# Spectral layers on one core: two H tiles behind the first product, one W tile between the inverses

## What was changed

The H transform ends two tiles earlier (`LATE_B` are tiles 25 and 26); these two follow the first product of the first step, and ScalarE takes its one of them behind the first step's relu. The second product of the first step waits for tiles up to 24, that of the next step for all. The first tile of the next unit's W transform stands between the inverse along H and the rows of the inverse along W, in bank 7 in place of bank 6, and waits only for the copy of the tile that held this bank.

```diff
+LATE_B = range(N_B - 2, N_B)
...
         def a_bank(j):
-            return bank[:, (6, 7, 4, 5)[j % 4], :]
+            return bank[:, (7, 6, 4, 5)[j % 4], :]
...
-            def w_transform(u):
+            def w_transform(u, tiles):
                 pe.wait_ge(x_ready, (u + 1) * NCHUNK)
-                for j in range(N_A):
+                for j in tiles:
                     if j == 2:
                         pe.wait_ge(rows_ready, u * NCHUNK + (DRAINED - 2))
...
-            def h_transform(u):
+            def h_transform(u, tiles):
                 pe.wait_ge(a_taken, u * N_A + N_A)
-                for j in range(N_B):
+                for j in tiles:
...
                 n = first_tile(s)
                 pe.wait_ge(o1_ready, u * N_TILE + first_tile(s + 1))
                 if n == 0:
+                    for e in range(2):
+                        pe.wait_ge(b_taken[e], u * b_copies(N_B - 1, e) + b_copies(LATE_B[0] - 1, e))
+                if s == 1:
                     for e in range(2):
                         pe.wait_ge(b_taken[e], (u + 1) * b_copies(N_B - 1, e))
...
                     if s >= 1:
                         last.then_inc(round_done, 1)
                         mlp_rounds(u, s - 1)
+                    else:
+                        h_transform(u, LATE_B)
...
                     last.then_inc(c_done, 1)
+                if u + 1 < n_unit:
+
+                    pe.wait_ge(c_taken[1], (u + 1) * (N_C // 2) - 1)
+                    w_transform(u + 1, range(1))
                 for e in range(2):
                     pe.wait_ge(c_taken[e], (u + 1) * (N_C // 2))
...
-                w_transform(u)
+
+                w_transform(u, range(1 if u else 0, N_A))
                 if u:
                     rows(u - 1, TAIL)
-                h_transform(u)
+                h_transform(u, range(LATE_B[0]))
...
+            def take_tiles(u, tiles):
+                for j in tiles:
+                    if b_engine(j) == 0:
+                        act.wait_ge(b_done, u * N_B + (j + 1))
+                        take_b(copy, j, 0)
+
             def layers(u):
                 for s in range(N_STEP):
                     g, layer = s % N_G, s // N_G
+                    if s == 1:
+                        take_tiles(u, LATE_B)
...
-                for j in range(N_B):
-                    if b_engine(j) == 0:
-                        act.wait_ge(b_done, u * N_B + (j + 1))
-                        take_b(copy, j, 0)
+                take_tiles(u, range(LATE_B[0]))
```

## What the kernel has to compute

```python
xh = rfft2(x, axes=(1, 2))                      # x is (2, 128, 128, 768) float32
xh = xh.reshape(B, H, W // 2 + 1, 8, 96)        # 8 blocks of 96 channels
o1r = relu(ein(xr, w1[0]) - ein(xi, w1[1]) + b1[0])
o1i = relu(ein(xi, w1[0]) + ein(xr, w1[1]) + b1[1])
o2r = ein(o1r, w2[0]) - ein(o1i, w2[1]) + b2[0]
o2i = ein(o1i, w2[0]) + ein(o1r, w2[1]) + b2[1]
y = softshrink(o2r, 0.01) + 1j * softshrink(o2i, 0.01)
return irfft2(y, axes=(1, 2)) + x
```

## Where the time went without the edit

| what | value |
|---|---|
| time, median of 3 runs | 5278.15 us (5277.78 to 5279.44) |
| profiled execution: time / span | 5278.51 us / 5276.3 us |
| TensorE (PE) busy | 5138.0 us, 97% |
| VectorE (DVE) busy | 3228.2 us, 61% |
| GpSimd (POOL) busy | 2718.1 us, 52% |
| ScalarE (ACT) busy | 1870.8 us, 35% |
| mean granted TensorE clock | 1.0 of full speed |

### Its profile

How to read it: one execution, slowest core, us unless ns; L and a number is a source line. 1 busy time by engine, 2 the same in 40 slices (tenths; PEclk the granted TensorE clock), 3 DMA queues, 4 the chain that set the end, 5 groups by cost and what they waited for, 6 DMA issues and landing times.

```text
span 5276.3 us, 109456 instructions
## 1 busy us (share of the span) xinstructions
PE 5138.0 (97%) x45296; PEld 3220.3 (61%) x45296; DVE 3228.2 (61%) x5565; ACT 1870.8 (35%) x3569; POOL 2718.1 (52%) x2132
## 2 busy tenths in 40 slices
PE   6999999999999999999999999999999999999999
PEld 4565565755657566574665756657566575664755
DVE  5575655756556565565656656566565665656556
ACT  2242332523325233252432424324243342433424
POOL 3826628266281753817538174481744717347163
PEclk9999999999999999999999999999999999999999
DMA  4022140221402214022140311403123140231203
GB/s 109 14 67 56 25 103 14 70 53 25 106 10 70 53 26 106 10 72 51 26 106 13 80 40 37 95 16 91 26 51 81 23 96 15 62 70 26 55 5 73
DMA packets 583284, 281.10 MB, mean 53 GB/s; under 512 B 551440, under 2 KB 558096, under 8 KB 582800
## 3 DMA queue, kind: packets, MB, share of 16 engines
q1 hardware_dynamic: 582800, 274.09, 22.5%
HBM read 122.23 MB, written 100.66 MB: 42 GB/s over the span
## 4 chain that ended last, share of the span: by engine, by line
PE 94%; DVE 3%; issue 1%; ACT 1%; DMA 0%; SPq 0%; POOL 0%; DVEq 0%; POOLq 0%; ACTq 0%
PE bank L513 58%; PE bank L487 7%; PE bank L705 7%; PE bank L504 4%; PE bank L634 4%; PE bank L640 3%; PE bank L719 3%; PE bank L694 3%; PE bank L721 3%; PE bank L507 2%; DVE S L810 1%; DVE S L812 1%; ACT O L764 1%; DMA T<-x 0%; DVE S L297 0%
## 5 line engine op out<-in xcount | busy, mean ns | idle before, releaser
L513 PE MATMUL bank<-S,M 64*64 64x512 f32 (+2 forms) x15552 | 1821.7, 550 | 62.8 <-DVE S L812 30.2
L513 PE MATMUL bank<-O,M 64*64 64x512 f32 (+2 forms) x15552 | 1819.2, 550 | 1.6
L810 DVE SCALAR_TENSOR_TENSOR S<-bank,prm,S 128x512 f32<-128x512 f32 (+1 forms) x1152 | 851.7, 739 | 1331.6 <-PE bank L513 1331.6
L764 ACT ACTIVATE O<-bank,prm 128x512 f32<-128x512 f32 (+1 forms) x1296 | 786.6, 645 | 2290.6 <-PE bank L513 2272.0
L513 PEld LDWEIGHTS bank<-S,M 64*64 64x64 f32 x15552 | 857.1, 132 | 861.4 <-issue 756.6
L513 PEld LDWEIGHTS bank<-O,M 64*64 64x64 f32 x15552 | 867.4, 132 | 693.8 <-issue 589.1
L441 POOL TENSOR_SCALAR S<-S,prm 128x1024 f32<-128x1024 f32 (+2 forms) x432 | 1116.1, 2584 | 0.0
L812 DVE SCALAR_TENSOR_TENSOR S<-bank,prm,S 128x512 f32<-128x512 f32 (+1 forms) x1152 | 858.6, 745 | 40.6
L437 POOL TENSOR_TENSOR mark<-const 1x1 f32<-1x1 f32 x432 | 79.8, 185 | 1282.7 <-PE bank L513 1282.7
L444 POOL TENSOR_SCALAR S<-S,prm 128x512 f32<-128x512 f32 x384 | 596.2, 1553 | 0.0
L412 POOL TENSOR_TENSOR w_in<-w_in,const 128x768 f32<-128x768 f32 x16 | 23.5, 1466 | 1054.5 <-DMA par_in<-par 1054.5
(11 more groups left out here) (68 smaller groups left out, 4625.1 us busy)
## 6 DMA issues: line engine op xcount, KB each, us to landing
T<-x SPq DMA_DIRECT2D x64, 768.0 KB, 9.0
T<-x SPq DMA_DIRECT2D x32, 1536.0 KB, 14.3
out<-ring_own SPq DMA_DIRECT2D x256, 192.0 KB, 3.2
out<-O SPq DMA_DIRECT2D x240, 192.0 KB, 3.2
ring_own<-S SPq DMA_DIRECT2D x336, 128.0 KB, 2.4
w_in<-w SPq DMA_DIRECT2D x48, 384.0 KB, 3.1
ring_own<-S SPq DMA_DIRECT2D x48, 112.0 KB, 2.3
out<-O SPq DMA_DIRECT2D x16, 144.0 KB, 2.4
```

Of the source, the lines that this page charges most:

```text
L513: return mm(o[c * NB:(c + 1) * NB], m[r * NB:(r + 1) * NB, col:col + NB], v[r * NB:(r + 1) * NB], start=start, stop=stop)
L764: act.activation(O1[s % 2][0:rows, t, 0:n], mix_bank(t)[0:rows, 0:n], ACT.Relu, bias=bias).then_inc(o1_ready, 1)
L810: dve.scalar_tensor_tensor(v, y, q[0:rows, hi:hi + 1], v, ALU.max, ALU.add).then_inc(upper_added, 1)
```

## A guess before measuring

TensorE, busy 97% of the span, was taken as the bound; 5278 us less 24 us from the late H tiles and zero from the W tile gave about 5254 us, 8 times in 10 between 5243 and 5266 us.

## On the chip

About level: a run takes 0.43% less time than it did.

The kernel takes 5256.01 us (median of 6 runs, 5253.7 to 5258.67) against 5278.38 us before in the same runs: 22.4 us less, ratio 0.9957, 95% interval 0.9944 to 0.997. The profiled execution took 5256.48 us, its span 5254.3 us.

What follows compares the result with a forecast made beforehand.

Steps and rivals of the forecast that it cites:

- Two H tiles, 1.75 us, cover the hole of 1.59 us: Behind the first step's first product: tiles 25 and 26 fill TensorE's wait for ScalarE in 16 units, gaining about 24 us.
- The 0.1 us: First step: perhaps 0.1 us per unit taken off the 1.59 us gained by the late H tiles.
- the overshoot: First step: the two late H tiles run some 0.16 us longer than the 1.59 us hole.
- the turns between product shapes: Around the late H tiles: extra switches between product shapes, put at nothing more than the 0.16 us overshoot.
- The first product may start two tiles earlier: First step: the first product starts two tiles earlier, its inputs and banks coming from tiles taken long before.
- The W tile fills the hole before the rows: Before the rows of the inverse along W: a 0.9 us W tile fills a 0.88 us hole, 14.0 us in all.
- the third W tile then waits as long as was won: Next W transform: TensorE waits 0.9 us for VectorE's last join; second half gains zero, give or take 0.1 us x 15.
- The way to no gain: W tile delays rows 0.9 us (13 us), turns cost 0.7 us per unit (11 us): 5278 us; within 0.2%: 0.10.

## Looking back

### Why the prediction was right

The main cause of the 22.4 us is the hole behind the first product of each unit. TensorE waited 1.59 us for ScalarE's relu, which empties the banks that the second step's first product writes, and two H tiles now run in that time. With the two late H tiles alone the kernel took 5255.94 us, with the W tile between the inverses alone 5278.61 us, against 5278.4 us before and 5256.0 us with both.

- *Two H tiles, 1.75 us, cover the hole of 1.59 us, and the gain is that hole less perhaps 0.1 us per unit, about 24 us.* The mechanism is confirmed: the wait for the relu fell from 29.9 to 4.6 us, and with three late tiles in place of two the time stayed at 5256.52 us, so it is the hole that pays. At the first step the size was right as well. As means over the units, the H transform takes 1.75 us less (22.07 to 20.32 us), and from the first product of the first step to that of the second it is 0.26 us more (6.08 to 6.34 us). That leaves 1.48 us per unit, where the forecast had 1.59 less 0.1, or 1.49 us. The 0.1 us stood for the overshoot and the turns between product shapes. The overshoot costs nothing, as the tiles' whole time is saved in the H transform. The turns cost 0.15 us: two tiles take 1.90 us behind the product against 1.75 us in the H transform, and three take 2.77 against 2.62 us, so this is paid once and not per tile. That 1.48 us came out all the same is because the hole was 1.63 us by starts: the late tiles begin 4.45 us behind the first product's start, and the second step had begun 6.08 us behind it. The measured 22.4 us are 1.40 us per unit. The other 0.08 us lie in the later steps, where a few units of either kernel take up to 1.0 us more than the rest; no run ties that difference to the change.

- *The first product may start two tiles earlier, its inputs and banks being long free.* Confirmed: it starts 20.32 us after the first H tile in place of 22.07 us, and in the unit read from the trace it starts before the copy of tile 24 does (1385.40 against 1385.52 us), with no wait.

- *The W tile fills the hole before the rows, and the third W tile then waits as long as was won.* Confirmed: the products of the inverse along H, the rows and the next unit's W transform take 63.30 us per unit together, the same to 0.01 us before and after. The wait before the rows went from 14.0 to 0.9 us, and a new wait of 11.2 us stands before the third W tile. The reason is the bank: the third W tile takes the bank of the last row chunk that came before it, and VectorE's join of that chunk (its sums and differences, written out of the bank) ends 1.75 us after TensorE has gone on to the W tiles. Two W tiles had covered that time; with one of them moved forward it is open. With the W tiles over five banks, so that the third takes one freed a chunk earlier, the wait vanished and the kernel took 5243.25 us, 12.8 us less than the change. So the tile's move is worth its 0.89 us per unit only if something else covers the join.

- *The way to no gain, rows delayed by the W tile and dear turns around the late tiles.* Neither came. That way had put 0.9 us per unit on the rows and 0.7 us on the turns. The rows start 22.48 us after the first product of the inverse along H in both kernels, and the turns cost 0.15 us per unit.

The Trainium skill's page Perfetto Trace Analysis (section Optimization Strategy) says that the same gap, repeating on the engine that should be saturated, can mean that there are too few buffers for the next tile. The trace agrees: 15 waits of some 0.75 us (11.2 us in all), which went away when the W tiles had a fifth bank, one that comes free a row chunk earlier.

### What to carry to other kernels

Work moved into a hole pays only if it was not covering a wait where it stood. Before it is moved, look at the first instruction behind its old place that waits for another engine, and compare the times: here two tiles of 0.9 us stood before a join that ended 1.75 us later, so that neither could be spared. When a wait has only changed its place, see whether the buffer that it waits for can be exchanged for one that comes free earlier; and a hole is filled once, so more work than it holds brings nothing.

### What the runs showed of the hardware

TensorE's busy time grew by 4.1 us (5138.0 to 5142.1 us) though no matmul was added. In the trace, a W tile that is followed by other work or by a wait has 1.05 to 1.06 us from its first start to its last modelled end, while tiles in a stream follow each other at 0.90 us. The idle time that the profile lists before the third W tile, 0.74 us, is therefore shorter than what the wait cost, 0.89 us by the stretch that became shorter when the wait went away. The Trainium skill's page TensorE: Matmul & The Clock Gate (section Step-by-step: what each phase is for) says that the drain of a matmul is hidden behind the next one in a stream; these rows agree in direction, but as the ends are modelled they do not measure a drain. To size a wait on a pipelined engine, starts are safer than idle times.
